# A first row maximum ahead of contexts and rotations on VectorE, and the last token chunk reloaded after the last exponential

## What was changed

On VectorE each step now begins with the maximum of its first unit; then come the evacuation of the contexts of the step before, the rotation (`rope`) of a projection chunk that ended in the step before, the maximum of the second unit, and the reciprocals. Before, the order was evacuation, both maxima, reciprocals, rotation. The four reloads of the last token chunk, and that chunk's part of heads 28 to 30, are issued behind the last exponential instead of in the last steps; heads 28 to 30 of the other three chunks are reloaded one step later than before. The first eight output chunks come in the order 0, 1, 2, 4, 5, 6, 3, 7: the two of the last token chunk come last, and the other six run through 28 of the 32 products ahead of them. Banks follow the position in that order.

```diff
--- before.py
+++ after.py
@@ -155,18 +155,20 @@
         ROPED[_n] = len(ROPED) + 1
 
 
-FIRST8 = [2, 3, 4, 5, 6, 7, 0, 1]
+
+FIRST8 = [0, 1, 2, 4, 5, 6, 3, 7]
+BANK8 = [2, 3, 4, 5, 6, 7, 0, 1]
 ORDER = FIRST8 + list(range(8, 4 * NEC))
 POS = {n: i for i, n in enumerate(ORDER)}
 WBANK = [2, 3, 4, 5, 0, 1]
 
 
 def w_bank(n):
-    return n if n < 8 else WBANK[(n - 8) % 6]
+    return BANK8[POS[n]] if n < 8 else WBANK[(n - 8) % 6]
 
 
 def b_bank(n):
-    return n if n < 8 else 6 + n % 2
+    return BANK8[POS[n]] if n < 8 else 6 + n % 2
 
 
 def gt_slot(n):
@@ -178,9 +180,10 @@
 RELOADS = [[] for _ in range(NSTEP + 8)]
 for _tc in range(4):
     for _i in range(4):
-        _s = max(i for i in range(NSTEP) if 4 * NSL - 4 + _tc in ENDS[i])
-        RELOADS[_s + 1 + _i].append((_tc, _i))
-RELOADS[NSTEP - 5].append((4, 0))
+        _s = max(i for i in range(NSTEP) if 4 * NSL - 4 + _tc in ENDS[i]) + 1 + _i if _tc < 3 else NSTEP
+        RELOADS[_s].append((_tc, _i))
+RELOADS[NSTEP - 4].append((4, 0))
+RELOADS[NSTEP].append((5, 0))
 
 
 class Sems:
@@ -191,7 +194,7 @@
         "d_q0a d_q0b d_cs0 d_cs1 d_cs2 d_cs3 d_bc0 d_bc1 d_o00 d_o01 d_o02 d_o03 d_o10 d_o11 d_o12 d_o13 "
         "d_o20 d_o21 d_o22 d_o23 d_lows d_vt0 d_vt1 "
         "d_tr0 d_tr1 d_tr2 d_tr3 d_tr4 d_tr5 d_tr6 d_ctx0 d_ctx1 d_low d_xT0 d_xT1 d_xT2 d_xT3 "
-        "d_in0 d_in1 d_in2 d_in3 d_in4 d_in5 "
+        "d_in0 d_in1 d_in2 d_in3 d_in4 d_in5 d_in6 "
         "d_o0 d_o1 d_o2 d_o3 d_o4 d_o5 d_o6 d_o7 "
         "v_con v_bn v_agg v_rec v_nmr s_std s_aff g_aff t_tr s_xev t_wfree "
         "t_R s_lg t_r1 v_rmx s_rex v_rrc v_rsc t_r2 v_sc8 t_ex s_scE v_lows "
@@ -507,7 +510,16 @@
                 e.tensor_tensor(lowc[:, tc * 512:tc * 512 + 512], pb[(8 + tc) % 2][:], scE[tc % 2][:],
                                 ALU.mult).then_inc(S["v_lows"], 1)
 
+            def row_maximum(s, b):
+                u, n = unit(s, b), unit_cols(s, b)
+                o = u % 3 * 1024
+                e.wait_ge(S["t_S"], u + 1)
+                e.reduce_max(st[:, NM + u % 12:NM + u % 12 + 1], psS[:, o:o + n], axis=AX.X,
+                             negate=True).then_inc(S["v_mx"], 1)
+
             for s in range(NSTEP + LAG + 2):
+                if s < NSTEP:
+                    row_maximum(s, 0)
                 if pv_of(s - 1) is not None:
 
                     k = pv_of(s - 1)
@@ -520,19 +532,17 @@
                     e.tensor_copy(rbs[:], o[:, 256:512]).then_inc(S["v_rb"], 1)
                     e.wait_ge(S["v_rb"], k + 1)
                     e.tensor_tensor(cst[k % 2][:], o[:, 0:256], rbs[:], ALU.mult).then_inc(S["v_ctx"], 1)
-                if s < NSTEP:
-                    hg, r = divmod(s, 16)
-                    for b in range(units(s)):
-                        u, n = unit(s, b), unit_cols(s, b)
-                        o = u % 3 * 1024
-                        e.wait_ge(S["t_S"], u + 1)
-                        e.reduce_max(st[:, NM + u % 12:NM + u % 12 + 1], psS[:, o:o + n], axis=AX.X,
-                                     negate=True).then_inc(S["v_mx"], 1)
-                    if units(s) == 2:
-                        e.wait_ge(S["v_mx"], u + 1)
-                        e.tensor_tensor(st[:, NB + s % 12:NB + s % 12 + 1],
-                                        st[:, NM + (u - 1) % 12:NM + (u - 1) % 12 + 1],
-                                        st[:, NM + u % 12:NM + u % 12 + 1], ALU.min).then_inc(S["v_nb"], 1)
+                if 1 <= s <= NSTEP:
+                    for ci in ENDS[s - 1]:
+                        if chunk_name(ci)[0] != "V":
+                            rope(chunk_name(ci))
+                if s < NSTEP and units(s) == 2:
+                    u = unit(s, 1)
+                    row_maximum(s, 1)
+                    e.wait_ge(S["v_mx"], u + 1)
+                    e.tensor_tensor(st[:, NB + s % 12:NB + s % 12 + 1],
+                                    st[:, NM + (u - 1) % 12:NM + (u - 1) % 12 + 1],
+                                    st[:, NM + u % 12:NM + u % 12 + 1], ALU.min).then_inc(S["v_nb"], 1)
                 if s >= 1 and (s - 1) % 2 == 1 and s - 1 < NSTEP:
 
                     k = (s - 1) // 2
@@ -556,10 +566,6 @@
                     e.wait_ge(S["v_rhi"], k + 1)
                     e.tensor_tensor(st[:, RL + 2 * (k % 4):RL + 2 * (k % 4) + 2], rc, hi, ALU.subtract
                                     ).then_inc(S["v_rlo"], 1)
-                if 1 <= s <= NSTEP:
-                    for ci in ENDS[s - 1]:
-                        if chunk_name(ci)[0] != "V":
-                            rope(chunk_name(ci))
 
             for p, n in enumerate(ORDER):
                 e.wait_ge(S["t_W"], p + 1)
@@ -674,8 +680,10 @@
                 for tc, i in RELOADS[s]:
                     if tc < 4:
                         reload(e, tc, i)
+                    elif tc == 4:
+                        reload_heads(e, 28, 31, 0, 1536, 4)
                     else:
-                        reload_heads(e, 28, 31, 4)
+                        reload_heads(e, 28, 31, 1536, 2048, 5)
             for p in range(8):
                 n = ORDER[p]
                 e.wait_ge(S["t_B"], p + 1)
@@ -689,7 +697,7 @@
                 if p == 5:
                     store_context(e, NSTEP // 2 - 1)
                     attention_over(e)
-                    reload_heads(e, 31, 32, 5)
+                    reload_heads(e, 31, 32, 0, 2048, 6)
             stored = 0
             for n in range(8, 4 * NEC + 2):
                 while stored < min(n - 1, 2 * (n - 7)):
@@ -724,11 +732,12 @@
                         in_=ctxs[896 * i:896 * i + 896, tc * 512:tc * 512 + 512].rearrange("(c p) t -> p c t", p=128)
                         ).then_inc(S["d_in%d" % tc], 16)
 
-        def reload_heads(e, lo, hi, i):
+        def reload_heads(e, lo, hi, t0, t1, i):
             e.wait_ge(S["t_proj"], 4 * NSL)
             e.wait_ge(S["d_ctx0"], 64 * hi)
             e.wait_ge(S["d_ctx1"], 64 * hi)
-            e.dma_start(out=bigv[:, lo:hi, :], in_=ctxs[128 * lo:128 * hi, :].rearrange("(c p) t -> p c t", p=128)
+            e.dma_start(out=bigv[:, lo:hi, t0:t1],
+                        in_=ctxs[128 * lo:128 * hi, t0:t1].rearrange("(c p) t -> p c t", p=128)
                         ).then_inc(S["d_in%d" % i], 16)
 
 
@@ -978,15 +987,15 @@
                 pieces(2 * s + 1)
                 if s == NSTEP:
                     e.wait_ge(S["s_exp"], NU - 2)
-                    b_product(2)
-                    b_product(3)
+                    b_product(FIRST8[0])
+                    b_product(FIRST8[1])
                 if s == NSTEP + 1:
                     e.wait_ge(S["s_exp"], NU - 1)
-                    b_product(4)
-                    b_product(5)
+                    b_product(FIRST8[2])
+                    b_product(FIRST8[3])
                     e.wait_ge(S["s_exp"], NU)
-                    b_product(6)
-                    b_product(7)
+                    b_product(FIRST8[4])
+                    b_product(FIRST8[5])
 
             def w_product(n, c):
                 eb, tc = divmod(n, 4)
@@ -995,40 +1004,38 @@
                 if n < 8 and c == 0:
                     e.wait_ge(S["d_in%d" % tc], 64)
                 if n < 8 and c in (28, 31):
-                    e.wait_ge(S["d_in4"] if c == 28 else S["d_in5"], 16)
+                    e.wait_ge(S["d_in6"] if c == 31 else S["d_in5"] if tc == 3 else S["d_in4"], 16)
                 if c == 0:
                     if n < 8:
                         e.wait_ge(S["s_silu"], POS[n] + 1)
                     else:
-                        e.wait_ge(S["v_gate"], POS[WBANK[n - 8]] + 1 if n < 14 else n - 5)
+                        e.wait_ge(S["v_gate"], BANK8.index(WBANK[n - 8]) + 1 if n < 14 else n - 5)
                 ins = e.matmul(pw[w_bank(n)][:], ww[eb % 3][:, c * 128:c * 128 + 128], xnt(c, tc),
                                start=(c == 0), stop=(c == NEC - 1))
                 if c == NEC - 1:
                     ins.then_inc(S["t_W"], 1)
 
-            for c in range(4):
+            for c in range(28):
                 for n in FIRST8[:6]:
                     w_product(n, c)
-            e.wait_ge(S["v_ctx"], NSTEP // 2)
-            b_product(0)
-            b_product(1)
-            for c in range(4):
-                for n in (0, 1):
-                    w_product(n, c)
-            for c in range(4, 28):
-                for n in FIRST8:
+                if c == 3:
+                    e.wait_ge(S["v_ctx"], NSTEP // 2)
+                    b_product(FIRST8[6])
+                    b_product(FIRST8[7])
+            for c in range(28):
+                for n in FIRST8[6:]:
                     w_product(n, c)
             for n in FIRST8:
                 for c in range(28, NEC):
                     w_product(n, c)
-            e.wait_ge(S["v_gate"], POS[6] + 1)
+            e.wait_ge(S["v_gate"], BANK8.index(6) + 1)
             b_product(8)
             for n in range(8, 4 * NEC):
```

(2 more changed lines are left out.)

## The program it belongs to

```python
def attn(x, Wq, Wk, Wv, Wo):               # 32 heads of 128, 8 key/value heads, rotary q and k
    ...
    scores = jnp.einsum('bhgtd,bhkd->bhgtk', qg, k) / math.sqrt(DH)
    scores = jnp.where(causal, scores, finfo.min)
    attn = jax.nn.softmax(scores, axis=-1)
    ctx = jnp.einsum('bhgtk,bhkd->bhgtd', attn, v)
    ...
    return out @ Wo.T

def ffn(x, A, B, Wr, br):                  # 8 low-rank experts of rank 16, softmax router
    scores = H * softmax(x @ Wr.T + br)
    return 2.0 * einsum('bshr,hor,bsh->bso', einsum('bsd,hrd->bshr', x, A), B, scores)

xn = layernorm(x)
return x + attn(xn) * silu(ffn(xn))
```

## Where the time went without the edit

| what | value |
|---|---|
| time, median of 3 runs | 3302.25 us (3300.35 to 3304.08) |
| profiled execution: its own time | 3314.45 us |
| its span on the slowest core (cores 3283.7 to 3312.9) | 3312.9 us |
| TensorE matmul busy | 2979.4 us (90%) |
| VectorE busy | 1540.1 us (46%) |
| ScalarE busy | 998.7 us (30%) |
| GpSimd busy | 914.7 us (28%) |
| 300 to 2160 us: TensorE and VectorE busy, granted clock | 1709.00 and 1191.72 of 1860 us, 0.98 |
| 2260 to 2340 us: TensorE busy, granted clock | 45.54 of 80 us, 0.80 |
| 2340 to 2400 us: TensorE busy, granted clock | 35.14 of 60 us, 0.70 |
| 2440 to 3312 us: TensorE busy, granted clock | 858.72 of 872 us, 1.00 |

### Profiler output for the unedited kernel

The page is one execution under the profiler, slowest core; times in us unless marked ns, Lnnn a source line. Parts: engine busy times, 40 slices in busy tenths (PEclk is TensorE's granted clock), DMA queues, the critical chain, the costliest instruction groups (busy, mean ns, idle before and its releaser), DMA issues.

```text
span 3312.9 us, 53953 instructions; the slowest of 8 cores (3283.7 to 3312.9 us)
## 1 busy us (share of the span) xinstructions
PE 2979.4 (90%) x15477; PEld 1509.9 (46%) x15780; DVE 1540.1 (46%) x3414; ACT 998.7 (30%) x2011; POOL 914.7 (28%) x1712
## 2 busy tenths in 40 slices
PE   2799999998998999999999899987599999999999
PEld 2444544444444544444445444443244444444444
DVE  4723756656666656666665665675300000000000
ACT  4722433433344334334333343343300000000000
POOL 2312323323333323233333232322122222222222
PEclk7899999999999999999999999998699999999999
DMA  8814666676676567667666567669844444444442
GB/s 205 230 38 74 105 98 96 105 109 103 98 110 111 92 93 111 103 103 108 103 106 106 90 103 111 101 107 219 185 105 114 107 113 114 107 115 111 109 115 74
DMA packets 773612, 373.01 MB, mean 113 GB/s; under 512 B 617032, under 2 KB 714704, under 8 KB 773328
## 3 DMA queue, kind: packets, MB, share of 16 engines
q1 hardware_dynamic: 627440, 215.34, 35.7%
q0 software_dynamic: 75456, 87.07, 18.1%
q10 hardware_dynamic: 70432, 67.13, 6.4%
HBM read 258.74 MB, written 50.86 MB: 93 GB/s over the span
## 4 chain that ended last, share of the span: by engine, by line
PE 68%; DVE 12%; issue 8%; DMA 6%; ACT 2%; SPq 1%; ACTq 1%; DVEq 1%; POOL 0%; POOLq 0%
PE pb L806 27%; PE pw L1004 26%; DVE st L529 6%; PE pb L946 5%; PE psS L915 5%; DMA pt<-pr 3%; DMA xs<-x_tok 2%; ACT pr L666 1%; DVE rbs L520 1%; DVE rsw L454 1%; PE pb L941 1%; SPq L389 1%; DVE st L433 1%; DVE qr L461 1%; PE racc L878 1%
## 5 line engine op out<-in xcount | busy, mean ns | idle before, releaser
L806 PE MATMUL pb<-big,wreg 128*128 128x512 bf16 x5828 | 1426.6, 382 | 14.8 <-DVE cst L522 5.1
L666 ACT ACTIVATE pr<-psS,st 128x1024 bf16<-128x1024 f32 (+7 forms) x768 | 658.3, 861 | 808.3 <-DVE st L533 493.1
L529 DVE TENSOR_REDUCE st<-psS 128x1 f32<-128x1024 f32 (+7 forms) x768 | 684.2, 910 | 400.8 <-PE psS L918 286.4
L806 PEld LDWEIGHTS pb<-big,wreg 128*128 128x128 bf16 x6016 | 565.6, 98 | 601.3 <-issue 21.8
L1004 PE MATMUL pw<-big,wreg 128*128 128x512 bf16 x2758 | 619.2, 380 | 4.0 <-ACT gt L716 1.2
L766 POOL TENSOR_SCALAR dhi<-id_b,st 128x128 bf16<-128x128 bf16 x512 | 219.5, 429 | 1135.9 <-DVE st L557 1113.0
L568 DVE TENSOR_TENSOR gt<-gt,pw 128x512 f32<-128x512 f32 x128 | 88.1, 688 | 829.9 <-PE pw L1004 817.0
L915 PE MATMUL psS<-k,qr 128*128 128x512 bf16 (+3 forms) x1262 | 362.7, 353 | 82.0 <-ACT pr L666 79.3
L1004 PEld LDWEIGHTS pw<-big,wreg 128*128 128x128 bf16 x2816 | 275.3, 98 | 333.8 <-issue 2.0
L797 POOL TENSOR_TENSOR gt<-gt,xt 128x512 f32<-128x512 f32 x128 | 160.8, 1256 | 691.2 <-DVE gt L568 683.6
L716 ACT ACTIVATE gt<-pw 128x512 f32<-128x512 f32 x128 | 75.8, 598 | 836.8 <-PE pw L966 766.0
(11 more groups left out here) (78 smaller groups left out, 1601.5 us busy)
## 6 DMA issues: line engine op xcount, KB each, us to landing
xs<-x_tok SPq DMA_DIRECT2D x64, 512.0 KB, 7.7
xt<-xT SPq DMA_DIRECT2D x128, 256.0 KB, 3.8
outT<-gt ACTq DMA_DIRECT2D x128, 256.0 KB, 4.2
wreg<-wq POOLq DMA_DIRECT2D x248, 128.0 KB, 4.5
wreg<-wo POOLq DMA_DIRECT2D x88, 256.0 KB, 5.4
ctxs<-cst ACTq DMA_DIRECT2D x256, 64.0 KB, 1.6
big<-ctxs ACTq DMA_DIRECT2D x16, 896.0 KB, 11.9
pt<-pr SPq DMA_TRANSPOSE x768, 3.3
```

The costliest lines, as they stand in the source:

```text
L529: e.reduce_max(st[:, NM + u % 12:NM + u % 12 + 1], psS[:, o:o + n], axis=AX.X, negate=True).then_inc(S["v_mx"], 1)
L666: e.activation(pr[u % NPR][:, 0:n], psS[:, u % 3 * 1024:u % 3 * 1024 + n], AF.Exp, bias=bias, scale=1.0, accum_out=st[:, SM + u % 16:SM + ...
L806: ins = e.matmul(bank[:], ring_w(sl, c), xnt(c, tc), start=(c == 0), stop=(c == NEC - 1))
```

## Expected

The prediction took TensorE to bound the attention steps, with VectorE mostly waiting for it. Stalls of 84 us against 55 us returned made the steps about 29 us longer: 3302 + 29 - 15 = 3316 us, range 3265 to 3358 us.

## Timing with the edit

The kernel now needs 3.4% more time.

The kernel became slower: over the undisturbed executions the ratio to the kernel before is 1.0336, with a 95% interval from 1.0311 to 1.0361, about 111 us. Those executions took 3412.8 and 3416.7 us; in three others one die ran at a lower granted clock, and they are left out of every comparison here.

What follows compares the result with a forecast made beforehand.

Steps and rivals of the forecast that it cites:

- The stalls: Projection chunk starts in the attention steps: each waits for a delayed evacuation; 168 starts at 0.5 us cost 84 us.
- The one step that was worked out from the trace: A chunk start after eight old products: bank free about 1686.4 us, start otherwise near 1686.0, a stall near 0.5 us.
- the 58 with four left: Chunk starts where the ending chunk has four products per half step: a stall of over 1 us each.
- The short rows with eight products: Chunk starts in short rows where the ending chunk has eight products per half step: the stall is nil.
- The spread-out order: VectorE in the attention steps: moved rotations return 55 us of TensorE's waits for exponentials (56.8 us) and context evacuations (23.1 us).
- The end: End of the attention and start of the output: moving four reloads behind the last exponential makes it 15 us shorter.
- The half that I had counted: TensorE's 37.1 us wait for transposes at the end: a third, 12 us, saved by moving four reloads.
- The sum: Whole kernel: steps about 29 us longer, end 15 us shorter, 3302 to 3316 us; slower by over 0.2% given 0.51.

## Looking back

### Why the direction was right and the size was wrong

**The main cause.** The change put a row maximum on VectorE ahead of the evacuation of finished contexts from PSUM, and the next projection chunk on TensorE (32 products into one bank) needs the bank that this evacuation frees. From 300 to 2250 us TensorE, the engine that bounds the kernel, waited 4.9 us for it before and waits 105.9 us now, 120.2 us with the waits that the profile puts down to ScalarE: all 163 chunks that start in that stretch stall. With only the order on VectorE changed the kernel took 1.0308 times the time before, 102 us of the 111 us. With that order, but the evacuation first in the 180 steps in which a chunk ends and, but for eight, the next one starts, it took 0.9872.

**The stalls: 168 chunk starts at an estimated mean of 0.5 us, 84 us.** The prediction took the stall of one start from the trace, held others to be over 1 us or nil, and guessed the mean. The mechanism was right, and this term was mis-sized: the mean is the step that failed, and it is the larger part of the error. Between two kernels that differ only in the place of the first maximum, with the rotation moved in both, the ratio goes from 0.9869 to 1.0308, some 145 us. The idle time alone is 0.74 us at a start (120.2 us over 163), and 132.5 us at 171 of the 172 such starts of the whole stage. Part of the rest is hidden in busy time. In the kernel after, four projection products ahead of other work show 1.03 us, and the next instruction begins 0.87 us after their start (1730.94 to 1731.81). Where a stall follows, the same four take their 1.03 us, and the wait of 1.05 us is counted from there: the next product begins 2.07 us after their start (1732.08 to 1734.15), 1.20 us later than without a stall. So by this estimate a stall costs about 0.16 us more than its wait, 26 us over 163 starts. The traces agree: core 5 of two kernels that have the reloads of before and the rotation between the maxima, from first scores to last projection (columns: stretch, its length, TensorE busy with count, granted clock, DMA share, GB/s), the one with the maximum first, then the one with the evacuation first:

```profile
284.00:2386.00 2102.00, 1848.47 (x10211) 0.99 0.65 103
```

```profile
279.00:2248.00 1969.00, 1822.22 (x10212) 0.99 0.70 111
```

The same number of products is busy 26 us longer at the same clock. The Trainium skill, "TensorE: Matmul & The Clock Gate", section "Step-by-step: what each phase is for", says that the drain of one matmul overlaps the fill of the next; section "Single matmul latency" gives a single matmul's latency as the time of its columns and a constant of about 166 ns at full clock. This trace agrees with 0.16 us.

The one step that was worked out from the trace, with a maximum over 768 columns and eight products left of the old chunk, was forecast at 0.5 us, and a like one measured 0.56 us. Read start by start, the 105 starts with eight products left stalled 0.49 us in the mean, as forecast for that shape; the 58 with four left, which the prediction itself put at over 1 us, stalled 1.25 us; over all 172 (the prediction counted 168) the mean is 0.77 us. The short rows with eight products, which were to bring the mean down at no cost, do not occur: no start with eight products left has a maximum of fewer than 768 columns.

**The spread-out order: 55 us back from the waits for exponentials and evacuations.** Near in size, in part by luck, and wrong in half of its source. With the rotation alone moved between the two maxima, and the evacuation first, the kernel ran 43 us faster than before (0.9869). Over the stage with projections, on the mean of the cores, the waits of contexts for an earlier evacuation vanished (26.0 us), and the waits for exponentials fell by 5.1 us only, from 67.6 to 62.5 us. Another 17.4 us is busy time of TensorE: the same products took less of it, at a granted clock of 0.987 where it was 0.977. The prediction had no term for the clock, and why it follows the rotation's place stays open. The gain also depends on the rest of the order: with the maximum first, moving the rotation is worth 2.25% (1.0533 to 1.0308), some 74 us. Of that the chunk starts give 24.4 us (their waits fall from 158.0 to 133.6 us), the other waits 26.3 us, and 32.8 us are again busy time, at a clock of 0.990 where it was 0.972; these are stage means, and they add up to the stage's 83.4 us.

**The end: 15 us shorter.** Wrong: reloads and output order alone made the kernel 0.28% slower (1.0028), some 9 us. The half that I had counted did come there, 9.8 us from the last projection to the last exponential, and 10.7 us were lost again behind it; so the stages of the end came out even where 15 us were forecast, and the some 9 us are not found in them. I had looked only at the transposes of probabilities that the four reloads leave, and not at those that they meet. Issued behind the last exponential they run beside the last transposes of all, and nothing else is left there for TensorE: its wait for them went from 3.26 us in the kernel before to 13.96 us in the kernel after. With the reloads behind the last contexts the stretch from last exponential to first output product fell from 18.7 to 7.8 us, as before, and the whole to 0.9988 times the time before. That run also freed ScalarE, which had issued the reloads and so began the gates of the output late; the two were not told apart, and by an estimate from the timeline the transposes account for some 7 us. The Trainium skill, "DMA: Bandwidth & Descriptors", section "Queues, rings and completion order", says that a DMA engine takes turns between the queues that have work, packet by packet; the longer transposes fit that, but no run here shows the turns themselves.

**The sum.** Forecast +84 - 55 - 15 = +14 us; measured some +145 - 43 + 9 = +111 us. The direction is therefore no proof of the sum: it came out of a loss and a gain that were each mis-sized, the loss by 61 us.

### What to carry to other kernels

On an engine with slack, order the work by what the bottleneck engine waits for next, not by what keeps the slack engine evenly filled: an evacuation that frees a PSUM bank goes first wherever the bank is needed next, and the maximum could stay ahead in the 75 steps in which no chunk ends, at no cost that could be told. When a stall recurs, work out each of its shapes (here: columns of the maximum, and products left in the half step), multiply each by its count, and add what a stall costs on top of its listed wait. Look at the granted clock of a stage beside its waits before a gain is put down to waits alone. A bulk transfer that is moved away from one set of latency-critical transfers has to be checked against the set it then meets.

### What the runs showed that was not expected

One change held a gain and a loss that its total of 111 us does not show: the rotation alone gave 43 us, the maximum took 145 us. About a third of the gain came with a higher granted clock in the same stage. A stall of TensorE costs some 0.16 us beyond the idle time that a profile lists, which the profile counts as busy: 26 us here. And four reloads of 896 KB and one of 384 KB behind the last exponential lengthened the wait for the last transposes by 10.7 us, although the output did not need that data until 168 products (six chunks of 28) later.
